# Value sums in two halves, a bounded table chase, and membership per batch in an eight-layer transformer kernel

## The chip, the cores and the metric

The kernel runs on one core of one Trainium2 chip, as a single launch. The metric is the device time of that core in microseconds (us). The engines are PE (TensorE matmuls; PEld is its weight load), DVE (VectorE), ACT (ScalarE), POOL (GpSimd) and SP (the queue that issues most DMAs). Each engine has a sequencer in front of it that handles register work and hands the engine its instructions; the profile calls these PEq, ACTq, POOLq, DVEq and SPq. Engines run in their own order and meet at semaphores.

## The reference, cut to what matters

The activation `x` is 2 batches x 1024 tokens x 256. It goes through eight residual layers in a row: cross attention, experts, cross attention, self attention with experts, alignment, experts, cross attention, experts. Three of them are touched by the change: the two cross attentions to a context of 154 tokens (16 heads of 16), and the alignment.

```
def _L1_xattn_ref(x, context, context_mask, ...):      # _L3_xattn_ref is alike, without the rotation
    scores = einsum('bhqd,bhkd->bhqk', q, k) * SCALE    # masked
    attn = softmax(scores, axis=-1)
    out = einsum('bhqk,bhkd->bhqd', attn, v)
    return out.transpose(0, 2, 1, 3).reshape(B, Lq, H * hd) @ Wo + bo

def _align_one(small, large):                           # small: 154 x 256, large: 1024 x 256
    D = _pairwise_euclidean(small, large)
    R = _dtw_cost(D)                                     # R[i,j] = D[i,j] + min(up, left, diagonal)
    i_idx, j_idx, valid = _backtrack(R, 154, 1024)       # from the last cell back to the first
    return zeros.at[j_idx].add(small[i_idx] * valid)
x = x + tanh(g_xattn[2]) * vmap(_align_one)(ctx, layernorm(x))
```

## The kernel before, in words

**Cross attentions.** `context_attention` is called by `attention1` and `attention3`. After the projections it works through 64 units. A unit is one block of 128 query tokens against 4 heads (`HG = 4`) and all 154 context tokens. Four consecutive units (four token blocks, the same four heads) make a set, so there are 16 sets. All engines walk the same list `order`, in which entry k is a unit, the output projection of 512 tokens (`results`, after every 16 units), or `none` at the end.

For unit n, PE makes the scores (L1410 or L1412 is the mask, L1416 the products) in one of two slots of two PSUM banks each, `ring(k)`; the slot is free when ACT has read the unit two entries before (`free_ring`, semaphore `probs`). DVE takes the negative maximum (L1481), ACT the four exponentials with their sums (L1527), DVE the reciprocals (L1486), POOL the normalised probabilities `PN` (L1566, L1568). Three units later (`TURN_LAG`) PE transposes them (`turn`, L1432 for the first 128 context tokens, L1433 for the other 26 of all four heads). DVE copies the result into `PT` for three units of a set (L1494), ACT for the fourth (`copy_rest`, L1536), and DVE copies the remainder for the whole set into `PTT` (L1496).

When the unit at hand is five (`SUM_LAG`) past the last one of set t, PE runs `sums(t)` (L1446): four matmuls of `VM` with `PT` and four of `VT` with `PTT`, each writing 32 partitions of bank 7. It waits first for all copies of the set and for the bank. ACT then copies bank 7 out (`copy_sums`, L1542) and SP stores it by four DMAs.

**Alignment.** The dynamic programme runs on DVE and POOL and leaves, for each context row l, a table `to_column`: for each column the column at which the path enters row l. `tables(2)` makes it for rows 128 to 153 of both batches, `tables(0)` and `tables(1)` for rows 0 to 127 of batch 0 and batch 1. `chase` then follows the path backwards, row after row. ACT does batch 0 and POOL batch 1, at the same time. For each of 153 rows the engine's sequencer loads the next column number from the table into a register (`value_load`, L2261, L2269 or L2271) and the engine copies the value of `column` at that place into `HC` (L2263). The number loaded is the address of the next load, so the steps are strictly serial:

```
copy(HC[:, b, L - 1:L], column[:, S:S + 1])
e = eng.value_load(to_column[2][32 * b + TAIL - 1:32 * b + TAIL, S:S + 1])
for l in reversed(range(L - 1)):
    ins = copy(HC[:, b, l:l + 1], column[:, bass.ds(e, 1)])
```

DVE's `members` turns `HC` into 0/1 rows by four instructions (L2416, L2418, L2420, L2422): first for the tail rows of both batches, then, when both chases have ended (`chased` at 2), for rows 0 to 127 of batch 0 and of batch 1. PE multiplies these rows with the context (L2337, L2338), eight 128-token tiles for each batch in eight banks, and DVE adds the 16 tiles to `X` (L2446).

Of the kernel before, what the change touches and what calls it, by code (L numbers as in the profile page):

```python
# [15 lines left out]
P = 128  # L16
B = 2
S = 1024
# [8 lines left out]
TAIL = L - P  # L27
HG = 4
# [100 lines left out]
def build(nc, a, out):  # L129
# [13 lines left out]
    def at(sem, n):  # L143

        return begun[sem] + n
# [25 lines left out]
    sign_made = semaphore("sign_made")  # L171
    table_made = semaphore("table_made")
    tail_chased = semaphore("tail_chased")
    chased = semaphore("chased")
    member_made = semaphore("member_made")
    column_in = semaphore("column_in")
    tail_cleared = semaphore("tail_cleared")
# [82 lines left out]
    with ctx:  # L260
# [977 lines left out]
        def context_attention(name, tmp, gate, wq, wk, wv, wo, wqx, wkx, rows, parity, bo, scale, rope=None, mask=None, mask_row=None):  # L1238
# [145 lines left out]
                if n >= HG * NG + W_AFTER and (n - W_AFTER) % (HG * NG) == 0:  # L1384
                    order.append(("out", (n - W_AFTER) // (HG * NG) - 1))
            spare_bank = len(order)
            order += [("none", 0)] * (SUM_LAG + 1)
            order.append(("out", NT // HG - 1))

            def ring(k):  # L1390
# [2 lines left out]
            with nc.Block() as block:  # L1393
                @block.tensor
                def _(pe):
                    def free_ring(k):
                        if k >= 2:
                            kind, n = order[k - 2]
                            if kind == "unit":
                                pe.wait_ge(probs, at(probs, n + 1))  # L1400
                            elif kind == "out":
                                pe.wait_ge(x_used, at(x_used, HG * (n + 1)))

                    def scores(k, n):
                        m, quad, i, b, c = place(n)
                        free_ring(k)
                        for j in range(2):
                            bank = ps[:, ring(k) + j, 0:2 * L]
                            if mask is not None:
                                nc.tensor.matmul(bank, identb[:, :], mask[:, c, :].unsqueeze(1).broadcast_to([P, 2, L]), start=True, stop=False, skip_group_check=True)  # L1410
                            else:
                                nc.tensor.matmul(bank, mask_row[1][:, :], mask_row[0][:, b * L:(b + 1) * L].unsqueeze(1).broadcast_to([P, 2, L]),  # L1412
                                                 start=True, stop=False, skip_group_check=True)
                        for j in range(2):
                            at_rows = slice(64 * (quad % 2) + 32 * j, 64 * (quad % 2) + 32 * j + 32)
                            ins = nc.tensor.matmul(ps[:, ring(k) + j, 0:2 * L], QT[at_rows, quad // 2, c * P:(c + 1) * P], KM[at_rows, :, quad // 2, b, :],  # L1416
                                                   start=False, stop=True, skip_group_check=True)
                        ins.then_inc(scores_made, 1)

                    def turn(n):  # L1420
                        m, quad, i, b, c = place(n)
                        pe.wait_ge(normed, at(normed, n + 1))
                        if n >= 2:
                            before = n - 2
                            if before % HG == HG - 1:
                                pe.wait_ge(rest_copied, at(rest_copied, before // HG + 1))
                            else:
                                pe.wait_ge(turned_copied, at(turned_copied, before - before // HG + 1))
                        if n >= HG and i == 0:
                            pe.wait_ge(tails_copied, at(tails_copied, n // HG))  # L1430
                        for g in range(HG):
                            nc.tensor.transpose(ps[:, 4 + n % 2, g * P:(g + 1) * P], PN[n % 4][:, g * P:(g + 1) * P], ident[:, :])  # L1432
                        nc.tensor.transpose(ps[0:TR, 6, i * P:(i + 1) * P], PN[n % 4][:, HG * P:HG * L], ident[:, :]).then_inc(turned, 1)  # L1433

                    def sums(t):
                        m, quad, i, b, c = place(HG * t)
                        pe.wait_ge(turned_copied, at(turned_copied, (HG - 1) * (t + 1)))
                        pe.wait_ge(rest_copied, at(rest_copied, t + 1))
                        pe.wait_ge(tails_copied, at(tails_copied, t + 1))
                        if t >= 1:  # L1440
                            pe.wait_ge(sums_copied, at(sums_copied, t))
                        for last in (False, True):
                            for g in range(HG):
                                h = HG * quad + g
                                lhs, rhs = (VT[:, b, h, :], PTT[t % 2][:, :]) if last else (VM[:, b, h, :], PT[t % 2][:, g, :])
                                ins = nc.tensor.matmul(ps[32 * g:32 * g + 32, 7, :], lhs, rhs, start=not last, stop=last)  # L1446
                        ins.then_inc(pv, 1)

                    def results(k, m):
                        free_ring(k)  # L1450
                        for j in range(2):
                            pe.wait_ge(heads_stored[j], at(heads_stored[j], per * (NG // 2) * (m + 1)))
                        for i in range(HG):
                            c = HG * m + i
                            for kk in range(KD):
                                ins = nc.tensor.matmul(ps[:, ring(k) + i // 2, i % 2 * D:(i % 2 + 1) * D], AT[:, kk, c * P:(c + 1) * P], wo[:, kk, :],
                                                       start=(kk == 0), stop=(kk == KD - 1))
                            if i % 2:
                                ins.then_inc(y_out, 1)

                    done = 0
                    for k, (kind, n) in enumerate(order):
                        if kind == "unit":
                            scores(k, n)
                            done = n
                        elif kind == "none":
                            done += 1
                        else:
                            results(k, n)
                            continue  # L1470
                        if 0 <= done - TURN_LAG < n_units:
                            turn(done - TURN_LAG)
                        t, i = divmod(done - SUM_LAG, HG)
                        if i == HG - 1 and 0 <= t < n_sets:
                            sums(t)

                @block.vector
                def _(dve):
# [42 lines left out]
                def _(act):  # L1521
# [23 lines left out]
                    for k, (kind, n) in enumerate(order):  # L1545
# [7 lines left out]
                        t, i = divmod(done - TURN_LAG, HG)  # L1553
                        if i == HG - 1 and 0 <= t < n_sets:
                            copy_rest(t)
                        t, i = divmod(done - SUM_LAG, HG)
                        if i == HG - 1 and 0 <= t < n_sets:
                            copy_sums(t)

# [641 lines left out]
        def alignment():  # L2201
# [21 lines left out]
            with ExitStack() as own:  # L2223
# [32 lines left out]
                tiles = [(b, r, n) for r in range(2) for b in range(B) for n in range(2)]  # L2256
                def chase(eng, copy, b):

                    eng.wait_ge(table_made, at(table_made, 1))
                    copy(HC[:, b, L - 1:L], column[:, S:S + 1])  # L2260
                    e = eng.value_load(to_column[2][32 * b + TAIL - 1:32 * b + TAIL, S:S + 1])  # L2261
                    for l in reversed(range(L - 1)):
                        ins = copy(HC[:, b, l:l + 1], column[:, bass.ds(e, 1)])  # L2263
                        if l == P:
                            ins.then_inc(tail_chased, 1)
                        if l == P - 1:
                            eng.wait_ge(table_made, at(table_made, 2 + b))
                        if l >= P:
                            e = eng.value_load(to_column[2][32 * b + l - P:32 * b + l - P + 1, bass.ds(e, 1)])  # L2269
                        elif l:  # L2270
                            e = eng.value_load(to_column[b][l:l + 1, bass.ds(e, 1)])  # L2271
                    ins.then_inc(chased, 1)

                with nc.Block() as block:
                    @block.scalar
# [95 lines left out]
                    def _(dve):  # L2371
# [64 lines left out]
                        for b in range(B):  # L2436
                            members(2, (32 * b, 32 * b + TAIL), HC[32 * b:32 * b + TAIL, b, P:L], tail_members[32 * b:32 * b + TAIL, :], b == B - 1)
                        dve.wait_ge(member_made, at(member_made, 1))
                        dve.wait_ge(chased, at(chased, 2))
                        for b in range(B):  # L2440
                            members(b, (0, P), HC[:, b, 0:P], path[:, b * S:(b + 1) * S], True)
                            dve.wait_ge(member_made, at(member_made, 2 + b))
                        advance((dve_step, step.total))
# [5 lines left out]
                    def _(pool):  # L2449
# [27 lines left out]
                        chase(pool, nc.gpsimd.tensor_copy, 1)  # L2477
                advance((squares, 1), (norms, 1), (dist2, 8), (dist, 8), (pe_out, 8 + NT), (cst, 1), (cleared, 5), (loaded, 16), (context_split, 8),
                        *((x, 16 * 4) for x in dist_stored), *((x, 32) for x in skewed), *((x, 32) for x in signs_stored), (path_in, 16 * (3 + 6)),
                        (signs_by_row[0], 16 * 8), (signs_by_row[1], 16 * 4), (sign_made, NSTEP // 8 + 1), (table_made, 3), (tail_chased, 2), (chased, 2), (member_made, 3),  # L2480
                        (column_in, 16), (tail_cleared, 1), (row_free, 3 + NSTEP), (row_made, NSTEP), (x_used, NT))

        def store():
# [44 lines left out]
```

## Time and profile before

| | us |
|---|---|
| median of 3 runs | 2689.17 |
| lowest and highest | 2687.63, 2689.19 |
| the profiled execution, its own time | 2683.54 |
| its span, first to last instruction | 2681.8 |
| PE busy | 1924.2 (72%) |
| DVE busy | 1143.6 (43%) |
| ACT busy | 819.2 (31%) |
| POOL busy | 741.8 (28%) |

The stages follow each other with a barrier between them, so what a stage takes is on the path whatever the other stages do. In the profile's time the units of the first cross attention run from 669 to 836, those of the second from 2279 to 2446, and the alignment's chase from 1713.7 to 1839.9. A busy share is an average over all stages. Sequencer work (register operations, loads, asserts) isn't counted as busy: an engine that waits for its own sequencer shows as idle with the releaser "issue". The granted TensorE clock is a share of the full 2.4 GHz; 0.5 is 1.2 GHz.

### The profile page before, as it was taken

To read this page: it belongs to the slowest core of one execution; us is meant where nothing else is said; L and a number is where in the kernel's file an instruction comes from. 1 tells how busy PE (TensorE), PEld (TensorE's weight loads), DVE (VectorE), ACT (ScalarE), POOL (GpSimd) and SP (SyncE) were. 2 spreads that over 40 slices of the span, in tenths; PEclk is the share of its full clock that TensorE was granted. 3 is DMA by queue.
4 is the path that set the end of the run, shared out by engine and by line. 5 is a ranking of instruction groups with operands and counts; after the bars stand their busy time and mean duration, and the time that the engine had idled before them with its cause. 6 is when DMAs were issued, how large, how long until landed. Compare 5 with 4: busy or idle time off the path is not lost. (4 is left out here: it accounts for less than half of the span.)

```text
span 2681.8 us, 40085 instructions
## 1 busy us (share of the span) xinstructions
PE 1924.2 (72%) x12493; PEld 1394.2 (52%) x12493; DVE 1143.6 (43%) x3226; ACT 819.2 (31%) x2452; POOL 741.8 (28%) x1401
## 2 busy tenths in 40 slices
PE   4975899948996789998348440003599985997796
PEld 3324799944443435555347310003599973444696
DVE  3575111134565587774542469603311114565111
ACT  2531111100674347774101121121011111774132
POOL 0120222211552004443014167521122221552121
PEclk8996899978898889998569775556699996898698
DMA  4012899950000132220237431001699961001595
GB/s 150 24 40 79 312 331 324 328 177 1 11 14 10 64 101 59 64 64 9 79 124 269 141 53 23 15 6 38 226 347 323 324 224 56 11 13 48 210 344 196
DMA packets 246771, 350.65 MB, mean 131 GB/s; under 512 B 35063, under 2 KB 198296, under 8 KB 245813
## 3 DMA queue, kind: packets, MB, share of 16 engines
q1 hardware_dynamic: 227509, 311.25, 35.4%
q0 software_dynamic: 18784, 36.08, 4.0%
q10 hardware_dynamic: 320, 1.44, 0.3%
q8 instruction: 72, 1.18, 0.2%
q14 instruction: 86, 0.70, 0.1%
HBM read 290.25 MB, written 47.22 MB: 126 GB/s over the span
## 5 line engine op out<-in xcount | busy, mean ns | idle before, releaser
L1071 PEld LDWEIGHTS banks<-e_xt,w 128*128 128x128 f32 x3488 | 415.7, 195 | 7.2 <-issue 1.2
L1071 PE MATMUL banks<-e_xt,w 128*128 128x128 f32 x3488 | 416.1, 278 | 1.0 <-DMA w<-in_L_ffn_w_dram 1.0
L1084 PE MATMUL banks<-w,XN 128*128 128x256 f32 x1744 | 397.3, 380 | 0.0
L1084 PEld LDWEIGHTS banks<-w,XN 128*128 128x128 f32 x1744 | 322.8, 190 | 39.3
L1123 ACT ACTIVATE XN<-banks 128x512 f32<-128x512 f32 x180 | 107.5, 597 | 654.8 <-PE banks L1071 654.8
L1044 POOL DMA_INDIRECT expert_results<-XN,dest x121 | 119.6, 989 | 587.5 <-DVE XN L1162 480.6
L1040 POOL DMA_INDIRECT XN<-expert_rows,source x121 | 117.7, 973 | 387.8 <-POOLq L767 218.7
L1911 DVE TENSOR_REDUCE s_part_max<-banks 128x1 f32<-128x512 f32 (+1 forms) x320 | 189.5, 633 | 58.6 <-PE banks L1845 58.2
L2337 PE MATMUL banks<-t_CRP,XT 128*128 128x256 bf16 x48 | 9.2, 321 | 270.5 <-DVE XT L2422 270.5
L1149 DVE COPY e_xt<-banks 128x128 f32<-128x128 f32 x194 | 47.3, 286 | 350.6 <-PE banks L1062 350.6
L1942 ACT ACTIVATE s_PT<-banks 128x512 f32<-128x512 f32 (+3 forms) x384 | 172.9, 492 | 70.0 <-PE banks L1869 62.8
L1162 DVE COPY XN<-banks 128x256 f32<-128x256 f32 x102 | 43.3, 425 | 268.4 <-PE banks L1084 268.4
L424 PE MATMUL banks<-ident,XN 128*128 128x128 f32 x256 | 45.2, 359 | 151.6 <-DVE XN L394 151.6
L2337 PEld LDWEIGHTS banks<-t_CRP,XT 128*128 128x128 bf16 x48 | 5.5, 115 | 272.7 <-issue 271.3
L1842 PE MATMUL banks<-s_KS,s_QS 96*128 96x512 bf16 (+3 forms) x384 | 122.5, 340 | 11.7 <-PEq L1666 11.7
L1866 PE MATMUL banks<-s_QS,s_KS 99*128 99x512 bf16 (+3 forms) x384 | 123.3, 333 | 0.6 <-DMA s_QS<-s_turned 0.3
L424 PEld LDWEIGHTS banks<-ident,XN 128*128 128x128 f32 x256 | 43.1, 194 | 154.5 <-DVE XN L394 154.4
L1527 ACT ACTIVATE a3EX<-banks,a3nm 128x154 f32<-128x154 f32 x256 | 96.3, 390 | 40.7 <-DVE a3nm L1481 38.7
L1527 ACT ACTIVATE a1EX<-banks,a1nm 128x154 f32<-128x154 f32 x256 | 96.3, 390 | 40.7 <-DVE a1nm L1481 38.6
L1566 POOL TENSOR_TENSOR a1PN<-a1EX,a1rc 128x512 f32<-128x512 f32 x64 | 66.7, 1042 | 118.0 <-DVE a1rc L1486 118.0
L1566 POOL TENSOR_TENSOR a3PN<-a3EX,a3rc 128x512 f32<-128x512 f32 x64 | 66.7, 1042 | 98.1 <-DVE a3rc L1486 98.1
L1062 PE MATMUL banks<-ident,XN 128*128 128x128 f32 x242 | 49.5, 288 | 59.2 <-DMA XN<-expert_rows,source 59.2
(426 smaller groups left out, 3519.4 us busy)
## 6 DMA issues: line engine op xcount, KB each, us to landing
w<-in_L_ffn_w_dram SPq DMA_DIRECT2D x156, 1024.0 KB, 7.6
w<-in_L_ffn_W_dram SPq DMA_DIRECT2D x38, 1024.0 KB, 8.8
w<-in_L_ffn_w_dram SPq DMA_DIRECT2D x48, 512.0 KB, 4.6
expert_rows<-XN SPq DMA_DIRECT2D x5, 2048.0 KB, 8.1
XN<-expert_results SPq DMA_DIRECT2D x16, 512.0 KB, 6.6
XT<-expert_results SPq DMA_DIRECT2D x12, 512.0 KB, 8.4
s_QS<-q_parts SPq DMA_DIRECT2D x96, 64.0 KB, 2.7
s_KS<-k_parts SPq DMA_DIRECT2D x96, 64.0 KB, 2.8
```

Source lines behind the costliest of these rows:

```text
L424: ins = nc.tensor.transpose(ps[:, c2 % 4, k * D + j * P:k * D + (j + 1) * P], dst[:, 2 * c2 + j, k * P:(k + 1) * P], ident[:, :])
L1040: nc.gpsimd.indirect_dma_start(xr[:, t % 4, :], None, put, bass.IndirectOffsetOnAxis(ap=plan.source[:, t:t + 1], axis=0)).then_inc(x_in[t ...
L1044: nc.gpsimd.indirect_dma_start(result, bass.IndirectOffsetOnAxis(ap=plan.dest[:, t:t + 1], axis=0), y[:, t % 2, :], None).then_inc(y_store ...
L1071: ins = nc.tensor.matmul(ps[:, H_OUT + par * 2 + f // 4, f % 4 * P:(f % 4 + 1) * P], w1[:, u, k, f * P:(f + 1) * P], xt[:, par, k, :], sta ...
L1084: ins = nc.tensor.matmul(ps[:, Y_OUT[par], 0:D], hT[:, par, f, :], w2[:, u, f, :], start=(f == 0), stop=(f == fc - 1))
L1123: ins = nc.scalar.activation(hT[:, par, 4 * n:4 * n + 4, :].rearrange("p f q -> p (f q)"), ps[:, H_OUT + par * 2 + n, :], func)
L1527: ins = nc.scalar.activation(EX[n % 3][:, g, :], ps[:, ring(k) + g // 2, g % 2 * L:(g % 2 + 1) * L], ACT.Exp, bias=nm[:, n, g // 2, g % 2: ...
L1566: nc.gpsimd.tensor_tensor(PN[n % 4][:, 0:HG * P].rearrange("p (g l) -> p g l", g=HG), EX[n % 3][:, :, 0:P], rc[:, n, :].unsqueeze(2).broad ...
L1842: ins = nc.tensor.matmul(ps[:, BY_QUERY + m % 3, col:col + n], q[0:STACK, b * S + j * P:b * S + (j + 1) * P], k[0:STACK, b * S + k0:b * S ...
L1866: ins = nc.tensor.matmul(bank[:, 0:(q1 - q0) * P], KS[h % 3][0:STACK + 3, b * S + t * P:b * S + (t + 1) * P], QS[h % 3][0:STACK + 3, b * S ...
L1911: nc.vector.tensor_reduce(part_max[:, to:to + 12 * (nb - 1) + 1:12], ps[:, BY_QUERY + m % 3, 0:n].rearrange("p (c n) -> p c n", c=nb), AX_ ...
L1942: nc.scalar.activation(PT[b][:, to, :][:, ::order, :], ps[:, BY_KEY + (u * n2 + i) % 3, 0:(q1 - q0) * P].rearrange("p (c q) -> p c q", q=P ...
```

## The change

1. `sums(t)` is called in two halves. The first, four matmuls on `PT`, stays where it was; the second, four on `PTT`, comes one unit later, and with it ACT's copy of bank 7. Each half waits only for what it reads, and one more `none` stands at the end.
2. In `chase` the loaded register is given bounds (0 to 1024) that the code generator may take as known.
3. `chased` becomes one semaphore for each batch, and DVE waits for each just ahead of that batch's membership.

```
-                    def sums(t):
+                    def sums(t, last):
                         m, quad, i, b, c = place(HG * t)
...
+                        if last:
+                            pe.wait_ge(tails_copied, at(tails_copied, t + 1))
+                        else:
+                            pe.wait_ge(turned_copied, at(turned_copied, (HG - 1) * (t + 1)))
+                            pe.wait_ge(rest_copied, at(rest_copied, t + 1))
+                            if t >= 1:
+                                pe.wait_ge(sums_copied, at(sums_copied, t))
...
-                        t, i = divmod(done - SUM_LAG, HG)
-                        if i == HG - 1 and 0 <= t < n_sets:
-                            sums(t)
+                        for last in (False, True):
+                            t, i = divmod(done - SUM_LAG - last, HG)
+                            if i == HG - 1 and 0 <= t < n_sets:
+                                sums(t, last)
...
-                        t, i = divmod(done - SUM_LAG, HG)
+                        t, i = divmod(done - SUM_LAG - 1, HG)
                         if i == HG - 1 and 0 <= t < n_sets:
                             copy_sums(t)
...
+                    def entry(table, l, col):
+
+                        return eng.value_load(table[l:l + 1, col]).with_bounds(min_val=0, max_val=S)
...
-                        dve.wait_ge(chased, at(chased, 2))
                         for b in range(B):
+                            dve.wait_ge(chased[b], at(chased[b], 1))
                             members(b, (0, P), HC[:, b, 0:P], path[:, b * S:(b + 1) * S], True)
```

On ACT, at the start of the alignment's chase, before (ISA stands for a register operation or an assert of the sequencer; `t_CD` holds the tables and `HC`, `XT` holds `column`):

```order
L2260 COPY t_CD<-XT 128x1
L2261 TENSOR_LOAD t_CD
L2263 ISA x3
L2263 COPY t_CD<-XT 128x1
L2269 ISA x2
L2269 TENSOR_LOAD t_CD
```

The same place now:

```order
L2267 COPY t_CD<-XT 128x1
L2264 TENSOR_LOAD t_CD
L2270 ISA
L2270 COPY t_CD<-XT 128x1
L2264 ISA
L2264 TENSOR_LOAD t_CD
```

A step had seven instructions and has four; POOL's order changes in the same way. On PE, in the first cross attention, around one set's value sums before:

```order
L1432 MATMUL banks<-ident,a1PN 128x128 x4
L1433 MATMUL banks<-ident,a1PN 104x128
L1446 MATMUL banks<-a1PT,a1VM 32x512 x4
L1446 MATMUL banks<-a1PTT,a1VT 32x512 x4
L1412 MATMUL banks<-a1mrow,a1ones_b 128x308 x2
L1416 MATMUL banks<-a1KM,a1QT 128x308 x2
L1432 MATMUL banks<-ident,a1PN 128x128 x4
L1433 MATMUL banks<-ident,a1PN 104x128
L1412 MATMUL banks<-a1mrow,a1ones_b 128x308 x2
```

and now:

```order
L1432 MATMUL banks<-ident,a1PN 128x128 x4
L1433 MATMUL banks<-ident,a1PN 104x128
L1447 MATMUL banks<-a1PT,a1VM 32x512 x4
L1412 MATMUL banks<-a1mrow,a1ones_b 128x308 x2
L1416 MATMUL banks<-a1KM,a1QT 128x308 x2
L1432 MATMUL banks<-ident,a1PN 128x128 x4
L1433 MATMUL banks<-ident,a1PN 104x128
L1447 MATMUL banks<-a1PTT,a1VT 32x512 x4
L1412 MATMUL banks<-a1mrow,a1ones_b 128x308 x2
```

The four matmuls on `PTT` have moved behind the scores and the transposes of the next unit.

## Rows read from the trace of the kernel before

**Rows 1.** L2263 over the whole span: ns min/median/max of one, first and last start
```profile
L2263 POOL COPY t_CD<-XT x153: 179/185/2223, 1714.7 to 1839.7; 128x1 f32 x153
```
**Rows 2.** L2263 from 1740 to 1742.5, POOL's sequencer alone
```profile
L2263 POOLq FUSED_REGOPS  x7: 46/152/152, 1740.0 to 1742.4; - x7
...
L2263 POOLq SEQ_ASSERT  x3: 18/18/18, 1740.2 to 1741.8; - x3
```
**Rows 3.** L2271 from 1740 to 1741.5, POOL's sequencer
```profile
L2271 POOLq FUSED_REGOPS  x2: 46/46/46, 1740.4 to 1741.2; - x2
L2271 POOLq TENSOR_LOAD <-t_CD x2: 297/300/303, 1740.5 to 1741.3; - x2
```
**Rows 4.** Timeline, chase's end: start, us, engine, line, operation [idle before <- releaser]
```profile
1833.37 0.19 ACT L2263 COPY t_CD<-XT 128x1 f32 x1 [0.57 <-issue]
...
1835.68 0.18 POOL L2263 COPY t_CD<-XT 128x1 f32 x1 [0.90 <-issue]
...
1839.67 0.19 POOL L2263 COPY t_CD<-XT 128x1 f32 x1 [0.61 <-issue]
1839.96 0.29 DVE L2416 TENSOR_TENSOR t_CD<-t_CD,ident 128x128 f32<-128x128 f32 x1 [98.15 <-POOL t_CD L2263]
...
1843.72 0.29 DVE L2416 TENSOR_TENSOR t_CD<-t_CD,ident 128x128 f32<-128x128 f32 x1
...
1847.48 6.36 DVE L2446 SCALAR_TENSOR_TENSOR X<-banks,tg,X 128x256 f32<-128x256 f32 x16
```
**Rows 5.** L1116, a value load of ACT's sequencer in the last experts layer
```profile
L1116 ACTq FUSED_REGOPS  x27: 46/152/158, 2511.1 to 2646.2; - x27
```
**Rows 6.** L1156, the same of DVE's sequencer, same layer
```profile
L1156 DVEq FUSED_REGOPS  x33: 57/190/210, 2530.2 to 2656.5; - x33
```
**Rows 7.** Timeline from 1716 to 1745, two of DVE's scans
```profile
1722.44 2.29 DVE L2411 TENSOR_TENSOR_SCAN t_CD<-t_CD 128x1024 int32<-128x1024 f32 x1
...
1739.53 2.28 DVE L2422 TENSOR_TENSOR_SCAN t_CD<-t_CD 26x1024 bf16<-26x1024 f32 x1
```
**Rows 8.** Timeline of POOL beside the second of these scans
```profile
1739.57 2.61 POOL L2263 COPY t_CD<-XT 128x1 f32 x4 [0.62 <-issue]
1742.80 0.18 POOL L2263 COPY t_CD<-XT 128x1 f32 x1 [0.62 <-issue]
```
**Rows 9.** Timeline of PE in the first cross attention
```profile
742.22 0.27 PE L1433 MATMUL banks<-ident,a1PN 128*104 128x128 f32 x1
742.43 1.07 PE L1446 MATMUL banks<-a1PT,a1VM 128*32 128x512 f32 x8
743.31 1.04 PE L1446 MATMUL banks<-a1PTT,a1VT 104*32 104x512 f32 x8
744.29 0.43 PE L1412 MATMUL banks<-a1mrow,a1ones_b 128*128 128x308 bf16 x2
...
745.86 0.27 PE L1433 MATMUL banks<-ident,a1PN 128*104 128x128 f32 x1
745.97 0.42 PE L1412 MATMUL banks<-a1mrow,a1ones_b 128*128 128x308 bf16 x2
...
747.97 0.44 PE L1412 MATMUL banks<-a1mrow,a1ones_b 128*128 128x308 bf16 x2 [0.16 <-ACT a1EX L1527]
...
749.65 0.43 PE L1412 MATMUL banks<-a1mrow,a1ones_b 128*128 128x308 bf16 x2
```
**Rows 10.** Waits from 669 to 840: who waited for whom, us, times, longest
```profile
PEld banks L1412 <- ACT a1EX L1527: 19.3, 29, 1.9
```
**Rows 11.** Timeline at the end of the first cross attention's units
```profile
829.79 1.06 PE L1446 MATMUL banks<-a1PT,a1VM 128*32 128x512 f32 x8
...
830.64 0.39 POOL L1568 TENSOR_TENSOR a1PN<-a1EX,a1rc 128x104 f32<-128x104 f32 x1
```
**Rows 12.** Windows: us, PE, PEld, DVE, ACT, POOL busy (instructions), PEclk, DMA, GB/s
```profile
680.00:700.00 20.00, 19.85 (x91) 10.19 (x92) 10.50 (x20) 11.07 (x53) 8.53 (x13) 0.63 0.03 7
700.00:720.00 20.00, 19.68 (x135) 9.52 (x135) 13.32 (x28) 16.75 (x79) 12.45 (x18) 1.00 0.07 15
```

More of the change, by code:

```diff
@@ L173, in build @@
     tail_chased = semaphore("tail_chased")
-    chased = semaphore("chased")
+    chased = [semaphore(f"chased{i}") for i in range(2)]
     member_made = semaphore("member_made")
@@ L1386, in context_attention @@
             spare_bank = len(order)
-            order += [("none", 0)] * (SUM_LAG + 1)
+            order += [("none", 0)] * (SUM_LAG + 2)
             order.append(("out", NT // HG - 1))
@@ L1433, in turn @@
                         nc.tensor.transpose(ps[0:TR, 6, i * P:(i + 1) * P], PN[n % 4][:, HG * P:HG * L], ident[:, :]).then_inc(turned, 1)
-                    def sums(t):
+                    def sums(t, last):
                         m, quad, i, b, c = place(HG * t)
[L1437 to L1447, printed above, removed]
+                        if last:
[5 more added lines that the diff above has]
+                                pe.wait_ge(sums_copied, at(sums_copied, t))
+                        for g in range(HG):
+                            h = HG * quad + g
+                            lhs, rhs = (VT[:, b, h, :], PTT[t % 2][:, :]) if last else (VM[:, b, h, :], PT[t % 2][:, g, :])
+                            ins = nc.tensor.matmul(ps[32 * g:32 * g + 32, 7, :], lhs, rhs, start=not last, stop=last)
+                        if last:
+                            ins.then_inc(pv, 1)
                     def results(k, m):
@@ L2257, in chase @@
                 def chase(eng, copy, b):
+                    def entry(table, l, col):
+                        return eng.value_load(table[l:l + 1, col]).with_bounds(min_val=0, max_val=S)
                     eng.wait_ge(table_made, at(table_made, 1))
                     copy(HC[:, b, L - 1:L], column[:, S:S + 1])
-                    e = eng.value_load(to_column[2][32 * b + TAIL - 1:32 * b + TAIL, S:S + 1])
+                    e = entry(to_column[2], 32 * b + TAIL - 1, slice(S, S + 1))
                     for l in reversed(range(L - 1)):
@@ L2268, in chase @@
                         if l >= P:
-                            e = eng.value_load(to_column[2][32 * b + l - P:32 * b + l - P + 1, bass.ds(e, 1)])
+                            e = entry(to_column[2], 32 * b + l - P, bass.ds(e, 1))
                         elif l:
-                            e = eng.value_load(to_column[b][l:l + 1, bass.ds(e, 1)])
-                    ins.then_inc(chased, 1)
+                            e = entry(to_column[b], l, bass.ds(e, 1))
+                    ins.then_inc(chased[b], 1)
                 with nc.Block() as block:
@@ L2479, in alignment @@
                         *((x, 16 * 4) for x in dist_stored), *((x, 32) for x in skewed), *((x, 32) for x in signs_stored), (path_in, 16 * (3 + 6)),
-                        (signs_by_row[0], 16 * 8), (signs_by_row[1], 16 * 4), (sign_made, NSTEP // 8 + 1), (table_made, 3), (tail_chased, 2), (chased, 2), (member_made, 3),
+                        (signs_by_row[0], 16 * 8), (signs_by_row[1], 16 * 4), (sign_made, NSTEP // 8 + 1), (table_made, 3), (tail_chased, 2), *((x, 1) for x in chased), (member_made, 3),
                         (column_in, 16), (tail_cleared, 1), (row_free, 3 + NSTEP), (row_made, NSTEP), (x_used, NT))
```

## The prediction

> **What bounds the kernel now.** The stages follow each other with barriers, so I read the waits of the two kinds of stage that the change touches, and then the timeline at the place where each wait ends. In the alignment the reader should look at the end of the chase: DVE has stood idle for 98.15 us when POOL's last copy releases its membership [rows 4]. ACT's chase ended 6.3 us earlier, at 1833.56. So POOL's chase is the path, and behind it come two memberships of 3.76 us each (1839.96 to 1843.72 is one) and 16 adds of DVE in 6.36 us. POOL itself is hardly busy: a copy takes 0.18 us of a step of 0.80 us, and the other 0.61 us is "issue", the time of its own sequencer. There the step is laid out. In it stand a load of 300 ns [rows 3], a register operation of 152, one of 46 and an assert of 18 ahead of the copy [rows 2], and another assert and a register operation of 46 [rows 3] ahead of the next load. Their durations add to 580 ns, and what is missing to 800 ns, 220 ns, falls on seven instructions, or 31 ns behind each.
>
> In the cross attentions I read PE's order of time [rows 9]. Call the unit that the value sums follow a, and those behind it b, c and d. In one set b starts at 744.29, c at 745.97, d at 747.97 and the next a at 749.65. PE is nearly always busy (19.68 of 20 us in [rows 12]), and what it waits for is ACT's exponentials [rows 10]: from b to d are 3.68 us, from c to the next a again 3.68 us. A slot of scores takes that long to come round, while PE has 2 x 1.68 = 3.36 us of work for two units. So a set holds one wait of 0.32 us, which serves both pairs, and it is gone wherever the 1.86 us of value sums (742.43 to 744.29) lie between two units.
>
> **The chase's bounds.** Of seven instructions in a step, three go: both asserts, and the register operation that made the asserted truth value. Of the register operations the one of 152 ns stands right behind the load, and it is that one. The saving is 152 + 18 + 18 = 188 ns, plus three times 31 ns: 0.28 us of 0.80 us. Over the 152 steps between POOL's first and last copy [rows 1] this is 42.9 us. The copies lie 124.98 us apart, 0.822 us for a step, so about 3.4 us are pauses beyond the regular step; one shows as 0.90 instead of 0.61 [rows 4]. They come in equal distances, as a fetch of instructions would, and with 4 instructions instead of 7 I count 3/7 of them as gone, 1.4 us: 44 us in all. No table comes late for this: the last one is ready at 1724.73 [rows 7], and POOL needs it 25 steps of 0.52 us behind 1714.7, at about 1728.
>
> What isn't sure is whose the 152 ns are. If they belong to the comparisons, they go. If any register operation must stand 106 ns longer behind a load, until the value is usable, the next one inherits them. Bounds: 44 us at the one end and 44 - 152 x 0.106 = 28 us at the other. I take 44, for this row: the same operation behind a load has 152 ns on ACT's sequencer [rows 5] and 190 ns on DVE's [rows 6], and the short ones have 46 and 57 there. Both ratios are 1.25 and 1.24, so the extra part is longer by the same factor as plain register arithmetic. A wait for memory has no reason to stretch like that; a count of sequencer cycles has. The Trainium skill ("Advanced Engine Details and Errata", Clock Domains) gives 0.96 GHz for the Vector engine's sequencer and 1.2 GHz for the others, the same 1.25; by it both durations would be 182 cycles, and the 28 us end would be ruled out rather than unlikely.
>
> **Membership per batch.** ACT's step loses the same three instructions, from 0.76 us [rows 4] to about 0.49. Its chase still ends first: the lead is 6.3 us now and shrinks by 152 times the some 10 ns by which POOL saves more, to about 5 us. The membership of batch 0 (3.76 us) starts there and is done ahead of POOL's last copy, with a cover of 1 us; without cover it would cost what sticks out. DVE then has one membership behind POOL instead of two, and the adds begin 3.8 us behind it, not 7.6. Is PE late next? It has eight tiles of batch 0 ready while batch 1 is worked on, and the adds (0.4 us each) stay what sets the end. Gain 3.8 us.
>
> Something speaks against this. Beside DVE's scan from 1739.53 to 1741.81 [rows 7] POOL's copies stood still: four of them span 2.61 us, and single ones last up to 2223 ns [rows 1, 8]. The new scan of batch 0 falls into POOL's chase. But the next copy comes at 1742.80, 3.23 us behind the first of the four, four regular steps: the sequencer went on loading while copies waited, so this costs nothing unless the copies held, now 2.3 / 0.52 = 4 to 5, fill its queue. I take zero; the other end is the length of the scan, 2.3 us. The Trainium skill ("SBUF — State Buffer", SBUF: two separate sides) says that VectorE and GpSimd share one port pair by an exclusive lock held for a whole instruction. The held copies agree with it; if the whole step were held, the sum would be 2.3 us worse.
>
> **The sums in two halves.** The same eight matmuls run, so PE's work should stay, but there are two more borders. Going from a transpose to other scores costs 0.11 us (745.86 to 745.97), to value sums 0.21 (742.22 to 742.43). The first half takes 0.88 us when the second follows it (742.43 to 743.31); the second takes 0.98 us when scores follow (743.31 to 744.29). Cut apart, each set pays one more entry and exit: 0.10 + 0.10 = 0.20 us. Does the wait go in return? Now a to c holds both halves and b to d the second, but c to the next a holds none, so it still needs 3.68 us. The wait moves from before d to before a and stays 0.32 us. A set grows from 5.32 + 3.68 = 9.00 us to 5.52 + 3.68 = 9.20. Nobody else is late: ACT's copy of bank 7 moves behind b's exponentials, where ACT has 1 us free, and d's exponentials start 0.32 us later behind `copy_rest`, but the unit that needs their slot comes more than 4 us behind. Fifteen sets pay this, 3.0 us. In the last ones [rows 11] the transpose of unit 62 now stands behind the first half, at 829.79 + 0.98, but its probabilities are ready at 831.03, so 0.3 us are idle that the second half used to fill, and with the border I take 0.4 us. Bounds for a set: -0.12 us (the wait goes after all) to +0.52 (another wait of the same size). For each attention 3.4 us, for both 6.8 us slower.
>
> **The sum.** -44 - 3.8 + 6.8 = -41 us. The profiled execution took 2683.5 us (a span of 2681.8 and 1.7 around it), which would become 2642.5. The median of the runs is 5.6 us above it; I keep that distance: 2689.2 - 41 = 2648.
>
> **The rivals.** A: the 152 ns are a wait for the loaded value and stay. For it: all of them stand behind a load. Against it: the ratio of 1.25. 16 us are lost: 2664. B: in the cross attentions the wait goes with the split. For it: one wait of that size in a set [rows 10], and it is what a split could remove. Against it: no sums lie between c and a. Each set would be 0.12 us shorter, not 0.20 longer: 9.6 us less for 30 sets, 2638. C, the one on the other side: the split changes when TensorE's clock rises. At 680 to 700 the granted clock was 0.63, so about 74% of that stretch ran at 1.2 GHz, and PE put through 91 matmuls where it then put through 135 at 2.4 GHz [rows 12]. From this, work takes 1.79 times as long at 1.2 GHz. The sums are the densest work there; if the clock stayed low, each us of the stage run at half would cost 0.79 us, and from 52 of the two stages' 300 us on the whole gain is gone. One stage at half all through would add 114 us: about 2760. Against it: PE was as busy at the low clock as at the high one, and the clock rose during units. D: the bounds bring nothing, since the sequencer isn't what paces the step. Against it stands the idle time named "issue" and the sum of its parts. The time would be 2689 - 3.8 + 6.8 = 2692, the same within what can be told.
>
> **How the numbers follow.** Forecast 0.76, its own range 2641 to 2655: 2.3 us for a held queue, and some 4 us either way for the stages behind, whose phases of 1.2 and 2.4 GHz will fall differently. A 0.13, B 0.07, C 0.02, D 0.02. A range of 2639 to 2662 holds the forecast and parts of A and B, 8 in 10. A measurement here can tell about 0.2%, 5 us. Faster by more: forecast, A and B, 0.96; the same: D, 0.02; slower: C, 0.02.
>
> **What would show it.** In the profile after: no SEQ_ASSERT in the chase, its register operations all at 46 ns, POOL's step at 0.52 us and the chase ending near 1796 plus what the attention before it has grown (3.4 us). If register operations behind a load still read 152, A holds. DVE's idle time ahead of the first membership should end by ACT's last copy, and the adds start 3.9 us behind POOL's. In the attentions a wait of 0.16 us as the page shows it ahead of the next a alone, c to a at 3.68 us, and sets of 9.20 us. What would prove it wrong: sets at 8.9 us (B), or windows of these stages at a granted clock of 0.5 where they had 1.00 (C).

## The result, and the profile after

| | before | after |
|---|---|---|
| median of the runs | 2689.18 us (4 runs) | 2645.26 us (4 runs, 2640.33 to 2650.68) |
| ratio | | 0.9834, 95% interval 0.9809 to 0.9858 |
| the profiled execution | 2683.54 us | 2646.48 us |
| its span | 2681.8 us | 2644.7 us |

The kernel is 43.9 us faster, where the text above said 41. The two profiled executions differ by 37 us only. Single executions of either kernel lie up to 11 us apart, so what each part did is read stage by stage, and then confirmed with parts alone.

The chase first. These are the sequencers' rows of the two lines after the change (L2270 is the copy, L2264 the load), as in [rows 1 to 3]: name, count, ns min/median/max, first and last start.

```profile
L2270 ACTq FUSED_REGOPS  x153: 46/46/52, 1719.3 to 1795.3; - x153
L2270 POOLq FUSED_REGOPS  x153: 46/46/63, 1719.4 to 1800.5; - x153
L2270 ACT COPY t_CD<-XT x153: 191/191/193, 1719.4 to 1795.4; 128x1 f32 x153
L2270 POOL COPY t_CD<-XT x153: 178/184/2207, 1719.5 to 1800.6; 128x1 f32 x153
```

```profile
L2264 ACTq TENSOR_LOAD <-t_CD x153: 272/284/488, 1718.8 to 1795.0; - x153
L2264 POOLq TENSOR_LOAD <-t_CD x153: 283/293/506, 1718.8 to 1800.2; - x153
L2264 ACTq FUSED_REGOPS  x152: 46/46/52, 1719.4 to 1794.9; - x152
L2264 POOLq FUSED_REGOPS  x152: 46/46/46, 1719.5 to 1800.1; - x152
```

There is no assert left, and the register operation that now stands right behind the load takes 46 ns. POOL's copies span 81.1 us (1719.5 to 1800.6) instead of 125.0 [rows 1]. The end of the chase in the timeline, against [rows 4]:

```profile
1794.93 0.19 ACT L2270 COPY t_CD<-XT 128x1 f32 x1 [0.29 <-issue]
...
1795.40 0.19 ACT L2270 COPY t_CD<-XT 128x1 f32 x1 [0.29 <-issue]
...
1795.70 0.29 DVE L2423 TENSOR_TENSOR t_CD<-t_CD,ident 128x128 f32<-128x128 f32 x1 [56.13 <-ACT t_CD L2270]
...
1797.13 2.29 DVE L2429 TENSOR_TENSOR_SCAN XT<-t_CD 128x1024 bf16<-128x1024 f32 x1
1797.55 2.33 POOL L2270 COPY t_CD<-XT 128x1 f32 x5 [0.29 <-issue]
1799.57 0.80 PE L2344 MATMUL banks<-t_CRP,XT 128*128 128x256 bf16 x3 [221.36 <-DVE XT L2429]
1800.12 0.18 POOL L2270 COPY t_CD<-XT 128x1 f32 x1 [0.24 <-issue]
1800.63 0.18 POOL L2270 COPY t_CD<-XT 128x1 f32 x1 [0.33 <-issue]
1800.92 0.29 DVE L2423 TENSOR_TENSOR t_CD<-t_CD,ident 128x128 f32<-128x128 f32 x1 [1.50 <-POOL t_CD L2270]
```

```profile
1804.68 6.36 DVE L2453 SCALAR_TENSOR_TENSOR X<-banks,tg,X 128x256 f32<-128x256 f32 x16
```

ACT's last copy releases the membership of batch 0. DVE is done with it at 1799.42, 1.50 us ahead of the next membership and 1.4 us before POOL's chase ends; that is the cover. The adds start 3.87 us behind POOL's end (1800.81), not 7.62. The scan at 1797.13 held POOL's copies, five within 2.33 us, and the next one comes at 1800.12, 2.57 us behind the first of the five: five steps of 0.51 us. The sequencer was not held.

Then the first cross attention, PE's order of time, against [rows 9]:

```profile
748.24 0.44 PE L1412 MATMUL banks<-a1mrow,a1ones_b 128*128 128x308 bf16 x2
...
749.82 0.27 PE L1433 MATMUL banks<-ident,a1PN 128*104 128x128 f32 x1
750.02 1.06 PE L1447 MATMUL banks<-a1PTT,a1VT 104*32 104x512 f32 x8
751.02 0.43 PE L1412 MATMUL banks<-a1mrow,a1ones_b 128*128 128x308 bf16 x2
...
752.71 0.42 PE L1412 MATMUL banks<-a1mrow,a1ones_b 128*128 128x308 bf16 x2
...
754.71 0.44 PE L1412 MATMUL banks<-a1mrow,a1ones_b 128*128 128x308 bf16 x2 [0.16 <-ACT a1EX L1530]
...
756.48 1.07 PE L1447 MATMUL banks<-a1PT,a1VM 128*32 128x512 f32 x8
757.48 0.43 PE L1412 MATMUL banks<-a1mrow,a1ones_b 128*128 128x308 bf16 x2
```

Here b starts at 748.24, c at 751.02, d at 752.71, a at 754.71 and the next b at 757.48. A set takes 9.24 us instead of 9.00. The wait on ACT now stands before a, and c to a is 3.69 us, the same round trip of a slot as before.

The stages of the two profiled executions. An attention is measured from the start of its first scores to the start of its last add, the chase from the start of POOL's first copy to that of its last:

| us | before | after | difference |
|---|---|---|---|
| first cross attention, first scores to last add | 177.76 | 182.85 | +5.1 |
| second cross attention, first scores to last add | 178.29 | 182.14 | +3.9 |
| chase, POOL's first to last copy | 125.93 | 81.79 | -44.1 |
| last copy to the start of the adds | 7.82 | 4.05 | -3.8 |
| everything else | | | +1.9 |

### The profile page after: what moved, and what is told of

Same layout as the page of the kernel before. It is cut to its first block and busy times, and to the rows that moved or that the text cites. A ratio compares the mean times of both kernels' runs of the same rounds, so it can differ in the third digit from the quotient of the medians.

```text
span 2644.7 us, 39140 instructions
## 1 busy us (share of the span) xinstructions
PE 1937.1 (73%) x12493; PEld 1393.8 (53%) x12493; DVE 1143.6 (43%) x3226; ACT 815.8 (31%) x2452; POOL 744.5 (28%) x1401
```

## Experiments

All were run against the kernel before on the same chip. The times stand for a whole kernel and are medians; ratios, and microseconds worked out from them, are against before. The chips differ from experiment to experiment, so medians are compared directly only where the text says that they come from one chip.

**The split alone.** The kernel before with the attention part of the diff (`sums(t, last)`, `copy_sums` one unit later, one more `none`), nothing else.

```
-                        t, i = divmod(done - SUM_LAG, HG)
+                        for last in (False, True):
+                            t, i = divmod(done - SUM_LAG - last, HG)
```

> The kernel before with the value sums in two halves alone, the chase and its semaphore as they were. My theory: one more border for each of 30 sets (0.20 us) and the wait before the next a instead of before d; sets of 9.24 us instead of 9.00, two attentions together 7 to 9 us longer (units to last add 181 to 183 us instead of 177.8 and 178.3), 2696 us. Rival: the growth seen in the first profile (5.1 and 3.9 us) is the granted clock's phase and not the split; then the sets stay at 9.0 us and the time at 2689.

Measured: 2693.61 us, ratio 1.0017 (1.0008 to 1.0026), which is 2 to 7 us slower, less than the 7 to 9 expected. The sets are the same as in the whole change, b at 747.67 and the next b at 756.91:

```profile
747.67 0.43 PE L1412 MATMUL banks<-a1mrow,a1ones_b 128*128 128x308 bf16 x2
...
750.45 0.44 PE L1412 MATMUL banks<-a1mrow,a1ones_b 128*128 128x308 bf16 x2
...
754.13 0.43 PE L1412 MATMUL banks<-a1mrow,a1ones_b 128*128 128x308 bf16 x2 [0.16 <-ACT a1EX L1530]
...
756.91 0.43 PE L1412 MATMUL banks<-a1mrow,a1ones_b 128*128 128x308 bf16 x2
```

The growth of the sets, 0.24 us each at the full clock, is the split's, and the rival, that nothing but the clock grew them, falls. The two attentions took 184.2 and 181.9 us. Of the 6.4 us by which the first is longer than before some 2.7 are the clock: its low stretch lasted 31 us in this execution instead of 24, and the one set in which the clock rises took 14.2 us, against 11.5 in a profile of the whole change with 24 us.

**The bounds alone.** The hunks of `chase`, with one semaphore for both batches.

```
-                    e = eng.value_load(to_column[2][32 * b + TAIL - 1:32 * b + TAIL, S:S + 1])
+                    e = entry(to_column[2], 32 * b + TAIL - 1, slice(S, S + 1))
```

> The kernel before with the bounds on the loaded register alone, one semaphore for both chases. My theory: POOL's chase 82 us instead of 126, and both memberships behind it (adds 7.6 us behind POOL's last copy): 2645 us. Rival: the membership that now runs beside POOL's chase costs the chase something through the shared access of the two engines; then the chase here is shorter than the 81.8 us seen with it, by up to 2.3 us.

Measured: 2645.62 us, ratio 0.9837 (0.9824 to 0.9850), 44 us faster. Rival D of the prediction, that the bounds bring nothing, falls. POOL's copies run from 1714.4 to 1795.5:

```profile
L2267 POOL COPY t_CD<-XT x153: 180/185/2206, 1714.4 to 1795.5; 128x1 f32 x153
```

From the chase's first copy to its last this is 81.8 us without the membership of batch 0 beside it, and 81.8 with it. What DVE and POOL share cost the chase nothing.

**Membership per batch alone.**

```
-                        dve.wait_ge(chased, at(chased, 2))
                         for b in range(B):
+                            dve.wait_ge(chased[b], at(chased[b], 1))
```

> The kernel before with one chase semaphore for each batch alone. My theory: ACT's chase leads by 6.3 us, which covers a membership of 3.76 us, so the adds start 3.9 us behind POOL's last copy instead of 7.6, POOL's chase stays at 126 us: 2685.4 us. Rival: the scan of 2.3 us beside POOL's chase holds it up: 2.3 us less gain, 2687.7.

Measured: 2684.40 us, ratio 0.9977 (0.9966 to 0.9987), 3.5 to 9 us faster. In its timeline DVE is idle for 2.60 us between the two memberships, so batch 0 is done 2.5 us before POOL's chase ends, and the adds follow one membership later:

```profile
1838.96 0.29 DVE L2416 TENSOR_TENSOR t_CD<-t_CD,ident 128x128 f32<-128x128 f32 x1 [91.89 <-ACT t_CD L2263]
...
1845.00 0.19 POOL L2263 COPY t_CD<-XT 128x1 f32 x1 [0.61 <-issue]
...
1845.29 0.29 DVE L2416 TENSOR_TENSOR t_CD<-t_CD,ident 128x128 f32<-128x128 f32 x1 [2.60 <-POOL t_CD L2263]
...
1849.05 1.27 DVE L2446 SCALAR_TENSOR_TENSOR X<-banks,tg,X 128x256 f32<-128x256 f32 x3
```

**The change without the split.** Both alignment parts, the value sums whole.

> Bounds and membership per batch together, the value sums whole as before. My theory: the parts add, so this is the faster kernel: 44 and 3.8 us below before, 2641, and 7 to 9 us below the whole change on the same chip. Rival: the split costs nothing or helps (the unit's slots come free sooner); then this is as fast as the whole change or slower, 2645 or more.

Measured: 2642.20 us, ratio 0.9823 (0.9810 to 0.9836). The attentions took 178.4 us each, 4.4 and 3.7 less than with the split. By the ratios this is 3 us below the whole change, in place of the 7 to 9 expected, and the two intervals overlap: the whole kernels don't tell here whether the split costs anything, only the stages do.

**The whole change again.**

> The whole change once more, as the partner on one chip of the two below. My theory: 2645 to 2648, sets of 9.24 us in both attentions, POOL's chase 82 us. Rival (the clock's phase): in the first attention the clock rose 27 and 31 us after it fell with the split and 24 us without; if the split does this, it stays low for 27 us or more here too, and that attention again takes 183 us or more; if it is chance, 24 us and 181.5.

Measured: 2644.42 us, ratio 0.9833 (0.9819 to 0.9848). The attentions took 181.7 and 182.1 us, 3.9 and 3.8 more than before. In this execution the first attention's low clock lasted no longer than in the kernel before, so of the 5.1 us of the first profile some 1.2 were the clock, and not the split. The windows over its start show it (PEclk stands third from the end). The first profile after the change, with 27 us at the low clock:

```profile
671.00:698.00 27.00, 26.06 (x92) 12.22 (x92) 12.02 (x23) 16.09 (x74) 10.38 (x15) 0.51 0.00 1
```

The whole change again, with 24 us at the low clock (672.8 to 696.7):

```profile
671.00:696.00 25.00, 23.56 (x91) 11.65 (x90) 12.11 (x23) 15.31 (x73) 9.71 (x15) 0.54 0.00 1
697.00:722.00 25.00, 24.53 (x163) 11.21 (x161) 15.88 (x32) 18.40 (x86) 13.97 (x21) 1.00 0.07 15
```

And the kernel below whose comparison stands behind the copy. Its value sums are whole, and it has the 27 us too:

```profile
670.00:697.00 27.00, 26.17 (x98) 11.97 (x94) 12.07 (x23) 15.37 (x74) 11.03 (x16) 0.51 0.00 1
```

**The halves two units apart.** If the wait stands because nothing lies between c and the next a, a half behind a and a half behind c must remove it.

```
-                            t, i = divmod(done - SUM_LAG - last, HG)
+                            t, i = divmod(done - SUM_LAG - 2 * last, HG)
...
-                        t, i = divmod(done - SUM_LAG - 1, HG)
+                        t, i = divmod(done - SUM_LAG - 2, HG)
```

> The whole change with the second half of the value sums two units behind the first instead of one. My theory: the wait of 0.32 us stands because no sums lie between c and the next a. With a half behind a and a half behind c, each pair of units holds one half (1.1 us), so the wait goes: sets of 4 x 1.68 + 2 x 1.10 = 8.92 us instead of 9.24, 10 us less than the whole change over 30 sets, about 2637. Rival: the wait has another cause (ACT's copies in its queue); then sets stay at 9.2 and the time at 2646.

Measured: 2636.40 us, ratio 0.9809 (0.9789 to 0.9829), 8.0 us below the whole change on that chip. Past the attention's first units no scores of PE wait for ACT any more (14 did before, once in a set), and the set is 8.91 us (747.98 to 756.89):

```profile
747.98 0.44 PE L1412 MATMUL banks<-a1mrow,a1ones_b 128*128 128x308 bf16 x2
...
749.67 0.43 PE L1412 MATMUL banks<-a1mrow,a1ones_b 128*128 128x308 bf16 x2
...
752.43 0.43 PE L1412 MATMUL banks<-a1mrow,a1ones_b 128*128 128x308 bf16 x2
...
754.12 0.42 PE L1412 MATMUL banks<-a1mrow,a1ones_b 128*128 128x308 bf16 x2
...
756.89 0.44 PE L1412 MATMUL banks<-a1mrow,a1ones_b 128*128 128x308 bf16 x2
```

That shows where the wait comes from: it needs two units in a row without value sums. Against whole sums this arrangement wins little (attentions of 177.9 and 178.1 us against 178.4), since the borders take what the wait gave.

**Transposes moved, sums whole.** The same cure without a border: unit a makes no transposes, b those of the unit four back, c two units' worth, d one.

```
+            def to_turn(done):
+                units = ((), (done - 4,), (done - 4, done - 3), (done - 3,))[done % HG]
+                return [n for n in units if 0 <= n < n_units]
...
-                        if 0 <= done - TURN_LAG < n_units:
-                            turn(done - TURN_LAG)
+                        for n_ in to_turn(done):
+                            turn(n_)
```

DVE's copies follow the same list; the two alignment parts are in it, the split is not.

> Bounds and membership per batch, value sums whole, and unit a makes no transposes: PE does them one unit later, so that c has two units' transposes (0.6 us more) and the copies move with them. My theory: the pairs b to d and c to a then hold 3.36 + 0.60 us of PE's work, more than the 3.68 us that a slot takes, and no border is added: sets of 8.68 us, 0.32 less than before and 0.56 less than the whole change: about 2632. Rival: the copies of DVE and ACT, now two behind each other at c, come late for the maximum of d and give the gain back: sets of 9.0 us, 2641.

Measured: 2618.55 us, ratio 0.9735 (0.9720 to 0.9750), 26 us below the whole change. A set is 8.53 us (748.95 to 757.48), and PE has no idle time in it:

```profile
747.09 1.06 PE L1450 MATMUL banks<-a1PT,a1VM 128*32 128x512 f32 x8
747.98 1.04 PE L1450 MATMUL banks<-a1PTT,a1VT 104*32 104x512 f32 x8
748.95 0.43 PE L1416 MATMUL banks<-a1mrow,a1ones_b 128*128 128x308 bf16 x2
749.32 0.79 PE L1420 MATMUL banks<-a1KM,a1QT 32*128 32x308 f32 x4
...
751.71 0.66 PE L1436 MATMUL banks<-ident,a1PN 128*128 128x128 f32 x4
...
752.31 0.60 PE L1436 MATMUL banks<-ident,a1PN 128*128 128x128 f32 x4
...
752.86 0.42 PE L1416 MATMUL banks<-a1mrow,a1ones_b 128*128 128x308 bf16 x2
...
757.48 0.44 PE L1416 MATMUL banks<-a1mrow,a1ones_b 128*128 128x308 bf16 x2
```

That is 0.15 us less than expected, for two reasons in these rows: the sums now stand behind scores (L1420, then L1450) and not behind a transpose, and of two units' transposes in a row the second takes 0.55 us (752.31 to 752.86), not 0.60 (751.71 to 752.31). Against the whole change the split is undone here too, so the 26 us hold both. The windows show PE without a gap, 20.00 of 20 us where [rows 12] has 19.68:

```profile
700.00:720.00 20.00, 20.00 (x145) 9.55 (x143) 13.88 (x29) 17.36 (x82) 13.63 (x21) 1.00 0.07 16
```

**The comparison behind the copy.** The kernel before, with the copy's address taken from the bounded value and the next load's from the unbounded one.

```
-                        ins = copy(HC[:, b, l:l + 1], column[:, bass.ds(e, 1)])
+                        ins = copy(HC[:, b, l:l + 1], column[:, bass.ds(e.with_bounds(min_val=0, max_val=S), 1)])
```

> The kernel before, but the copy of each chase step takes its address from the bounded value, the next load from the unbounded one: behind the load stands the address arithmetic, then the copy, and only then the comparison with its assert. My theory: the 152 ns belong to the comparison: 46 ns right behind the load and 152 ns behind the copy; POOL's step 0.52 + 0.18 + 0.05 = 0.76 us, its chase 117 to 119 us. Rival: the first register operation behind a load takes 106 ns more whatever it is; then 152 ns stand right behind the load, the comparison reads 46 ns, and the whole step is as long.

Measured: one run, 2679.92 us; POOL's copies span 117.2 us (1718.3 to 1835.5). Behind the load, on L2263, the register operations read 46 ns:

```profile
L2263 POOLq FUSED_REGOPS  x3: 46/46/46, 1750.0 to 1751.5; - x3
```

and the 152 ns have moved with the comparison to L2271, behind the copy:

```profile
L2271 POOLq FUSED_REGOPS  x6: 46/99/152, 1750.1 to 1752.1; - x6
L2271 POOLq SEQ_ASSERT  x3: 18/18/18, 1750.3 to 1752.1; - x3
```

The 152 ns belong to the comparison. The operation right behind the load, which uses the loaded value, reads 46 ns, so it isn't held longer for standing there.

**Whole sums, with the transposes in place and moved, as a pair on one chip.**

> Bounds and membership per batch with whole value sums, again, as the partner of the next on one chip. From the first time: 47 us below before, 2642.

> The kernel with unit a's transposes one unit later, again. Its first profile had the two attentions 10.7 and 6.5 us shorter than with whole sums and transposes in place. My theory: that is what it is worth, 12 us from sets of 8.6 instead of 9.0 us and the rest from the granted clock, which rose 7 us earlier in the first attention of that execution; so 12 to 18 us below the partner here. Rival: the 24 us between the medians of the two on different chips hold, and something outside the attentions is faster too.

Measured: 2639.88 us, ratio 0.9819 (0.9802 to 0.9837), and 2623.57 us, ratio 0.9755 (0.9738 to 0.9773): 16 us apart on one chip. In their profiles the attentions took 179.9 and 178.7 us against 167.4 and 171.9, which is 19 us, so the attentions account for all of it. The rival falls. In the second attention, with 24 us at the low clock in both kernels, the difference is 6.8 us: that is what the moved transposes are worth at an equal clock. The other 5.7 us of the first attention's 12.5 go with a low stretch of 17 us instead of 27, and not with shorter sets alone.

## Why the prediction was right or wrong

**The bounds: right, 44 us for 44.** Three instructions went, POOL's step came to 0.52 us, and the bounds alone gave 44 us. The choice between 28 and 44 us rested on one ratio, 190 to 152 like 57 to 46 [rows 5, 6]. The profile after and the comparison moved behind the copy both bear it out, and rival A falls. The Trainium skill ("Advanced Engine Details and Errata", Clock Domains) gives 0.96 GHz for DVE's sequencer and 1.2 GHz for the others. Their ratio, 1.25, agrees with the 190 and 152 ns of this trace.

**The pauses: they shrank as said, by less.** Beyond the regular step POOL spent 3.1 us before and 2.2 us after, summed from the starts of its loads: 0.9 us gone, where I had read 3.4 us and counted 1.4 as gone. The recurring pauses of about 0.29 us come every 18 steps of 7 instructions before, every 32 steps of 4 after, and every 21 or 22 steps of 6 where the comparison stands behind the copy: each time about 128 instructions. Eight of them became five. Two others of 0.19 us stayed, in both kernels 26 and 90 steps into the chase. That a fetch of instructions makes them is not shown.

**Membership per batch: right, 3.8 us for 3.8.** The cover was 1.4 us, not 1. POOL's chase lost nothing to the scan beside it: 81.8 us with and without. The copies were held, one for up to 2.2 us, but five could wait while the loads went on, and they caught up in time. The Trainium skill ("SBUF — State Buffer", SBUF: two separate sides) describes an exclusive lock on the port pair that VectorE and GpSimd share. The held copies agree with it; no run here separates a lock from another cause.

**The split: the direction and the mechanism right, a term too small.** The step that failed is "each set pays one more entry and exit: 0.10 + 0.10 = 0.20 us". It was 0.24: each half alone takes 1.00 us from its first matmul to the next scores (756.48 to 757.48), not 0.98. A set with an output projection behind the second half paid 0.34 (12.44 to 12.78 us), since the projection took 3.56 us there and 3.45 behind a transpose. Over the twelve sets that lie wholly at the full clock this adds up to 3.1 us for each attention, of 3.9 and 3.8 us in the second profile, in place of the 3.4 forecast. The rest lies in the set in which the clock rises (0.4 to 0.5 us) and at the end of the stage. The wait moved to before a and kept its size, as said. Rival B, that the wait would go with this split, falls. The time of whole kernels shows the split smaller than the stages do: 2 to 7 us alone, and by the ratios 3 and 4 us between the whole change and the two measurements without the split, against 7.7 in the stages. The last two comparisons can't tell less than 5 to 6 us, but the interval of the first ends at 7.0. Whether anything is given back elsewhere stays open.

**The stages behind.** They were to differ by up to 4 us either way; the rest of the first profile was 1.9 us longer. Rival C, a low clock through an attention, didn't appear; the low stretch at the start of the first attention lasted 24 or 27 us in profiles with and without the split, and 31 us once with it, and behind it the sets ran at the full clock in all.

**The sum.** -44 - 3.8 + 6.8 = -41 against -43.9 measured. The median of the whole change, measured twice, is 2645.3 and 2644.4. With the attentions' true 7.7 instead of 6.8 my parts would give -40, so some 4 us of the measured gain have no place among them. The interval of the ratio, 38 to 51 us, holds the 40. That the forecast of -41 lay 1 us nearer to the median than these parts is luck: the split was taken too small.

## What to carry to other kernels

When an engine idles with the releaser "issue", lay out its sequencer's instructions with their durations: asserts and comparisons on loaded registers can cost more than the copy they protect, and a bound that is true by construction removes them. When a ring of two slots makes an engine wait, write down the work between reuses for every pair of entries; cutting a block helps only if a piece lands between the pair that is short, and each cut has a price at both ends. Here whole sums, with 0.6 us of other work moved two entries on, brought the kernel to 2619 and 2624 us, on one chip 26 us below the change studied. Part of that came with a clock that rose earlier, and why it did is open.

## What the runs showed of the hardware that I had not expected

The register operation of a bounds comparison takes 152 ns on ACT's and POOL's sequencers, those that make the address 46 ns. POOL's queue held five copies of one column while DVE's scan of 2.29 us ran, without a sign at its sequencer. And the granted clock of the first cross attention rose earlier when PE's transposes were moved: 17 us after it had fallen in both profiles of that kernel, where the other ten profiles of this study had 24 to 31 us. Its windows, against the 25 and 27 us above:

```profile
672.00:690.00 18.00, 16.66 (x64) 8.14 (x60) 8.70 (x16) 12.02 (x58) 6.88 (x10) 0.54 0.00 1
690.00:715.00 25.00, 25.00 (x176) 12.75 (x177) 16.90 (x36) 19.94 (x94) 15.82 (x23) 0.99 0.06 14
```

In the second attention it was 24 us in all twelve. Why, these runs don't say.
